# Four bulk loads moved from SyncE's queue to GpSimd, and to later points, in a fused attention and expert layer

### Which function is being tuned?

```python
# x: (2, 512, 256) f32, 16 heads of 16; Wq, Wk, Wv, Wp: (256, 256)
q, k, v = heads(x @ Wq.T), heads(x @ Wk.T), heads(x @ Wv.T)
attn = softmax(causal(q @ k.T / sqrt(16)))
x = layernorm(x + (attn @ v) @ Wp.T)
# 8 experts of width 96, two for each token, all computed densely
coeff = top2_weights(softmax(x @ router_w.T))
h = silu(einsum('th,eih->eti', x, gate_w)) * einsum('th,eih->eti', x, up_w)
out = layernorm(x + einsum('eth,te->th', einsum('eti,ehi->eth', h, down_w), coeff))
```

### What was edited?

The three loads after group 0's maxima and the one after group 2's leave SyncE's program. GpSimd issues x and wp when group 0's second pass begins and its maxima have landed, the down weights when group 1's has, and the gate and up weights at the last unit of group 2's second pass, ahead of the mask step of that unit.

```diff
                     if step == "NL" and g == 0:
                         fill(3)
-                        sp.dma_start(x[:, :, :], x_d).then_inc(ld_x, 16)
-                        sp.dma_start(wp[:, :, :], wp_d).then_inc(ld_wp, 16)
-                        sp.dma_start(wd_raw[:, :, :], wd_d).then_inc(ld_wd, 16)
-                    if step == "NL" and g == 2:
-
-                        sp.wait_ge(m_full, MISC[LATE[-1]] + 1)
-                        sp.dma_start(gu_raw, wgu_d).then_inc(ld_gu, 16)
...
             for step, g, u in PLAN:
+                if step == "S2" and u == 0 and g == 0:
+                    pool.wait_ge(nm_in[1], 16)
+                    nc.gpsimd.dma_start(x[:, :, :], x_d).then_inc(ld_x, 16)
+                    nc.gpsimd.dma_start(wp[:, :, :], wp_d).then_inc(ld_wp, 16)
+                if step == "S2" and u == 0 and g == 1:
+                    pool.wait_ge(nm_in[1], 32)
+                    nc.gpsimd.dma_start(wd_raw[:, :, :], wd_d).then_inc(ld_wd, 16)
+                if step == "S2" and u == NU - 1 and g == 2:
+                    pool.wait_ge(m_full, MISC[LATE[-1]] + 1)
+                    nc.gpsimd.dma_start(gu_raw, wgu_d).then_inc(ld_gu, 16)
                 if step == "S2" and u + 1 in MASK_AFTER:
```

### What does the profiler show before the change?

One profiled execution on the slowest core, in us unless ns is written; L12 is line 12 of the kernel. 1 busy time (PEld: TensorE's weight loads), 2 busy tenths in 40 slices (PEclk: granted clock), 3 DMA queues, 4 the chain that ended last, 5 costly groups with the idle time before them and its releaser, 6 DMA issues.

```text
span 223.4 us, 3073 instructions
## 1 busy us (share of the span) xinstructions
PE 191.6 (86%) x1027; PEld 127.1 (57%) x1027; DVE 130.7 (59%) x438; ACT 85.5 (38%) x172; POOL 57.9 (26%) x91
## 2 busy tenths in 40 slices
PE   5995988869999199997389867999999999999980
PEld 1454645455576054755247534546888878877780
DVE  6433699564768244987135963413447739398544
ACT  2130213543666134877142867184411422123210
POOL 8987000130222201322032883038002000020002
PEclk9997998895899656999769999799999999999998
DMA  5489955969059920006300000000000000002002
GB/s 150 180 129 117 118 69 90 227 237 112 3 174 198 148 53 0 6 3 100 43 6 2 1 1 4 0 0 0 3 0 0 1 3 1 0 0 97 0 0 94
DMA packets 6668, 13.24 MB, mean 59 GB/s; under 512 B 1398, under 2 KB 1654, under 8 KB 6390
## 3 DMA queue, kind: packets, MB, share of 16 engines
q1 hardware_dynamic: 6364, 12.51, 29.8%
q10 hardware_dynamic: 288, 0.52, 0.8%
HBM read 5.51 MB, written 1.05 MB: 29 GB/s over the span
## 4 chain that ended last, share of the span: by engine, by line
PE 67%; DMA 13%; DVE 11%; issue 3%; SPq 2%; ACT 2%; POOL 0%; DVEq 0%
PE bank L876 15%; PE bank L805 9%; PE bank L766 9%; PE bank L910 7%; PE bank L793 7%; DMA own_slots<-qk 5%; PE bank L747 5%; DVE bank L594 4%; DMA x1T<-nm_hi 4%; PE bank L829 3%; SPq L333 2%; DMA early<-wqkv_dram 2%; PE bank L753 2%; PE bank L888 2%; DMA own_slots<-nm_lo 2%
## 5 line engine op out<-in xcount | busy, mean ns | idle before, releaser
L594 DVE CUSTOM_DVE_ANT_0 bank<-bank,mask 128x512 f32<-128x512 f32 (+3 forms) x128 | 59.8, 517 | 31.5 <-PE bank L766 29.8
L499 ACT ACTIVATE pt<-bank 128x512 f32<-128x512 f32 (+1 forms) x88 | 47.1, 562 | 39.5 <-PE bank L793 38.9
L766 PE MATMUL bank<-own_slots 96*128 96x512 f32 (+3 forms) x112 | 37.5, 403 | 9.8 <-DMA own_slots<-qk 7.7
L427 POOL TENSOR_SCALAR_AFFINE_SELECT pt<-pt 128x512 f32<-128x512 f32 x32 | 20.1, 636 | 97.6 <-ACT pt L499 97.6
L876 PE MATMUL bank<-x1T,qk 128*128 128x512 f32 x144 | 36.3, 402 | 0.0
L766 PEld LDWEIGHTS bank<-own_slots 96*128 96x128 f32 x112 | 21.6, 216 | 24.0 <-DVE mx L594 10.1
L793 PE MATMUL bank<-own_slots 98*128 98x512 f32 (+3 forms) x112 | 33.1, 358 | 1.8 <-DMA own_slots<-nm_lo 1.7
L876 PEld LDWEIGHTS bank<-x1T,qk 128*128 128x128 f32 x144 | 26.8, 192 | 7.7 <-issue 2.1
L805 PE MATMUL bank<-pt,vv 128*32 128x512 f32 (+3 forms) x256 | 27.8, 515 | 0.2 <-ACT ot L506 0.2
L793 PEld LDWEIGHTS bank<-own_slots 98*128 98x128 f32 x112 | 20.2, 199 | 5.3 <-issue 2.4
L910 PE MATMUL bank<-own_slots 128*128 128x256 f32 x144 | 20.3, 290 | 0.2 <-DVE own_slots L707 0.2
(11 more groups left out here) (94 smaller groups left out, 210.5 us busy)
## 6 DMA issues: line engine op xcount, KB each, us to landing
own_slots<-qk SPq DMA_DIRECT2D x42, 128.0 KB, 5.3
early<-wgu_dram SPq DMA_DIRECT2D x1, 1536.0 KB, 9.2
x<-x_dram SPq DMA_DIRECT2D x1, 1024.0 KB, 7.2
out_dram<-x SPq DMA_DIRECT2D x4, 256.0 KB, 2.7
x1T<-qk SPq DMA_DIRECT2D x6, 128.0 KB, 4.8
wd_raw<-wd_dram SPq DMA_DIRECT2D x1, 768.0 KB, 9.9
early<-wqkv_dram ACTq DMA_DIRECT2D x2, 256.0 KB, 5.6
early<-xT_dram SPq DMA_DIRECT2D x2, 256.0 KB, 5.3
```

Of the source, the lines that this page charges most:

```text
L427: nc.gpsimd.affine_select(out=v, in_=v, compare_op=ALU.is_ge, fill=0.0, base=0, pattern=[[0, QH], [1, P]], channel_multiplier=-1).then_inc ...
L499: nc.scalar.activation(pt[:, g % 2, heads[0]:heads[-1] + 1, SEG[j]:SEG[j] + w], s2_bank[n % 3][:, 0:w * len(heads)].rearrange("p (h n) -> ...
L594: last = nc.vector.tensor_tensor_reduce(scores, scores, mask[:, S - w:S], 1.0, MASKED, ALU.add, ALU.max, mx[:, g % 2, h, t:t + 1])
L766: last = nc.tensor.matmul(s1_bank[n % 3][:, m * w:m * w + w], stack[SLOT[g]][0:MAXROW, 1, h, t * P:t * P + P], stack[SLOT[g]][0:MAXROW, 0, ...
```

### How fast was the old version?

| | before |
|---|---|
| time, median of 3 runs | 225.59 us (220.9 to 227.93) |
| span of the profiled execution | 223.4 us |
| PE busy | 191.6 us (86%) |
| DVE busy | 130.7 us (59%) |
| ACT busy | 85.5 us (38%) |
| POOL busy | 57.9 us (26%) |
| chain that ended last, by engine | PE 67%, DMA 13%, DVE 11% |
| DMA own_slots<-qk (fills) on that chain | 5% |
| DMA x1T<-nm_hi (maxima of group 3) on that chain | 4% |

### Faster or slower?

Slower: a run takes 2.2% more time than it did.

| | before | after |
|---|---|---|
| median of 18 runs each | 224.22 us (218.41 to 232.35) | 225.35 us (223.85 to 227.2) |
| ratio after to before | | 1.0222 (95% interval 1.0178 to 1.0265) |
| profiled execution: time, span | span 223.4 us | 223.85 us, span 222.1 us |
| TensorE's longest wait for the loads' sake | 5.27 us | 7.08 us |

The kernel did not become faster. The medians differ by 0.5%; the ratio with its interval compares only runs within 1.5% of each kernel's fastest, and the kernel before, which scatters four times as widely, has a few low ones, so the ratio is the larger figure. By the medians the loss is 0.5%, by the ratio 2.2%.

The account below looks back on a forecast made before the run. The prediction held that the wait moves from TensorE's operand to ScalarE's and the end stays. Its terms, -7.0 + 8.6 - 1.3 = +0.3 us, gave 225.9 us, range 221 to 231.5.

Parts of the forecast that it names:

- a change within 2%: Whole kernel: time within 2% of the kernel before, chance 0.5; faster by over 2% had 0.2, slower 0.3.
- the waits for the maxima of groups 1 and 3 go: TensorE in groups 1 and 3: its waits of 1.70 and 5.27 us for maxima in SyncE's queue come free.
- at most 7.0 us come free: TensorE's waits for group 1's and group 3's maxima: at most 1.7 and 5.3 us gained, 7.0 together.
- the load lands 10.9 us after the fill and the load start together: DMA engines after group 2's last mask: gate and up load plus fill, 2304 KB at 216 GB/s, take 10.9 us.
- ScalarE waits about 8.6 us: ScalarE after group 3's second exponential: it and everything behind it wait about 8.6 us for the gate and up load.
- scores made meanwhile spare 1.3 us: Scores made during ScalarE's wait spare it later waits like the 1.11 us one, by estimate 1.3 us.
- the price is this wait alone: ScalarE's wait for the gate and up load: the only cost counted, 8.6 us less 1.3 us spared.
- The slower case named in the prediction: Load and fill, interleaved, move at 144 GB/s, 16.4 us; load lands near 88.4, kernel takes about 231.4 us.

Follow-up runs that it names:

- the casts later: The changed kernel with only ScalarE's twelve casts of the gate and up weights moved in the plan from groups 3 to 5 to groups 4 and 5; 220.14 us.

### Why the predicted time came close and its terms did not

The main cause of the outcome: the 1536 KB gate and up load keeps the shared DMA engines busy, beside a fill of 768 KB, for longer than any place that was tried leaves free, and the change moved the wait for it from group 3's maxima to ScalarE's casts, where it costs more. With eleven twelfths of the load left out the changed kernel took 212.24 us, and 212.1 us with the small load back at its old place on SyncE; with the whole load they took 225.35 and 220.48 us. The other half of the change, x, wp and the down weights off SyncE, is good: with the gate and up load alone put back the kernel took 220.48 us, 3.3 under the median of the kernel before beside it (ratio 0.9883, 0.9782 to 0.9984). Moving the gate and up load as well lost 4.9 us again. It was the load and not the fill that ScalarE waited for: with eleven twelfths of the load left out its wait fell from 9.57 to 2.50 us and ended at 71.72 us, while the DMA engines were busy with the fill until about 75 us.

The predicted time, 225.9 us, is close to the 225.35 us measured, and part of that is luck. It was a gain of 7.0 us against a price of 7.3 us added to 225.59 us, the median of three runs of the kernel before; over 18 runs that median is 224.22. The change in time was forecast as +0.3 us, with a change within 2% as the likeliest case. Measured it is +1.1 us by the medians, and by the ratio 2.2%, some 5 us, just beyond that case. Point by point, in the profiled executions:

- That the waits for the maxima of groups 1 and 3 go: right. They fell from 1.70 and 5.27 us to 0.53 us and nothing.
- That at most 7.0 us come free, the length of the two waits: too small. Group 3's second pass started 11.3 us earlier (67.17 against 78.47). 1.7 us of that had arisen before the change acts (the first fill began at 8.76 against 10.46 us; both starts also occur among the profiles of the other changed kernels, 8.77 to 9.01 and 10.39 to 10.61). The other 9.6 us are the 5.27 us, 1.2 at group 1, and 3.1 that the prediction had no term for. By estimate that is the half clock: before, the short wait was followed by TensorE at a granted clock of 0.54 from 50.22 to 55.00 and of 0.50 from there to about 57 us; after, the clock stayed at 1.00.
- That the load lands 10.9 us after the fill and the load start together: nearly. Load and fill, issued from 67.07 us on, had landed at 78.67, 11.6 us, and their 2304 KB moved at 203 GB/s where 216 were assumed.
- That ScalarE waits about 8.6 us, of which scores made meanwhile spare 1.3 us: right in place, 9.57 us in length. By the trace the scores in hand spared TensorE 2.5 us, and it stood 7.08 us, close to the 7.3 of the sum.
- That the price is this wait alone, 8.6 less 1.3 us: this is the step that failed. From group 3's second pass to group 5's the kernel before took 22.84 us (78.47 to 101.31, its half clock included), the kernel after 33.17 (67.17 to 100.34): 10.3 us more instead of 7.3. The same two groups took 18.75 us with eleven twelfths of the load left out, without a wait and at full clock. So the kernel before lost 4.1 us there, all behind its wait, and the kernel after 14.4: 7.08 in the wait and 7.3 behind it, where the granted clock was 0.50 up to 96 us. By estimate the clock can account for that: half of the 9.6 and 16.8 us at 0.50 is 4.8 and 8.4 us at most. The prediction had put what follows a wait at nothing.

So -9.6 and +10.3 us stood where -7.0 and +7.3 were forecast: +0.7 instead of +0.3. Both sides missed the same thing, the clock that falls in a wait of TensorE and comes back late, and the misses nearly cancelled, which is luck. The +0.7 is of two single executions, and that of the changed kernel, 223.85 us, is the lowest of its 18. The Trainium skill, "TensorE: Matmul & The Clock Gate", Part 1, says that the array's clock depends on how busy it has been and has a half level. The trace agrees as to the fall and the level: granted clock 0.50, 1.2 of 2.4 GHz, behind each of these waits, and 1.00 from 67 to 86 us in the run without one. When the clock returns, the busy time does not tell: it stayed at 0.50 for 16.36 us in which the profile has TensorE busy throughout.

The slower case named in the prediction, load and fill together at 144 GB/s, did not come about: they moved at 203 GB/s.

What was wrong in the first account after the result, that the load merely leaves too late, fell with the load issued one group earlier by GpSimd: 221.7 us, with TensorE waiting 7.71 us for 8 KB of maxima that stood in another queue than the load. The Trainium skill, "DMA: Bandwidth & Descriptors", section "Issuing engines are not separate DMA queues", says that transfers started by ScalarE, SyncE or GpSimd run on the same 16 DMA engines and interleave, and that starting them from several engines saves only issue time. That run agrees: the maxima, issued behind a fill in SyncE's queue, took 10.96 us, against 8.50 us when they stood in one queue behind the load, and about 1.8 us, the median of that transfer for the other seven groups of that run.

What stays open: why the half clock lasts longer where ScalarE had waited than where only TensorE waited for maxima. Counted from the end of TensorE's wait, it lasted 16.8 us as changed and 16.4 us with SyncE issuing the load at the same late point. Behind waits for maxima it lasted 9.6 us in the kernel before, 7.2 us with the load put back on SyncE, 8.1 us with the load one group earlier on GpSimd, and 7.4 us with the casts later. The length of the wait does not order them: the longest, 7.71 us, was followed by 8.1 us. The long stretches go along with the high times, 225.35 and 224.59 us, but no run changed the clock alone.

### What carries over to other kernels?

Before moving a large load out of a queue, ask who else waits while the shared engines carry it, and when its own reader comes: moving it frees those behind it in the queue, not those whose transfers go on at the same time. Split a change of several loads into its parts; here moving three of them together paid, and moving the fourth did not. And price a wait of TensorE at its length and the half clock behind it: here the one wait of 7.08 us came with two groups that took 14.4 us longer than in the run without it (33.17 us against 18.75).

### What did the runs show of the hardware?

- Issuing a bulk load cost GpSimd little: 0.55 us for 1536 KB, at 67.74, and its next mask followed at 68.31 us. The load landed 10.9 us after its issue beside a fill, and 8.7 us from SyncE with the fill behind it.
- The half clock outlasts its cause by far. Behind the 7.08 us wait TensorE was busy for all of 16.36 us and yet at 0.50 throughout; with the gate and up load put back on SyncE, TensorE's wait ended at 74.56 us and the clock was at 0.50 only until about 82 us, as the busy time by stretch of that kernel shows below. A busy PE in these columns is not a PE at speed.

```profile
75.00:80.00 5.00, 5.00 (x21) 2.78 (x19) 2.64 (x14) 2.08 (x4) 0.00 (x0) 0.50 0.21 29
80.00:85.00 5.00, 5.00 (x32) 2.76 (x29) 3.07 (x10) 2.63 (x7) 0.63 (x1) 0.82 0.01 2
```
